# VectorE takes a period's halving or summing of gathered rows, and the normalization, ahead of the scan tick and the ranking piece

**Profiler page.** One profiled execution on the slowest core, in us unless ns is written; L12 is line 12 of the kernel. 1 busy time (PEld: TensorE's weight loads), 2 busy tenths in 40 slices (PEclk: granted clock), 3 DMA queues, 4 the chain that ended last, 5 costly groups with the idle time before them and its releaser, 6 DMA issues.

```text
span 5168.0 us, 63280 instructions
## 1 busy us (share of the span) xinstructions
PE 3458.3 (67%) x14840; PEld 2081.0 (40%) x14840; DVE 3716.8 (72%) x12857; ACT 2926.6 (57%) x7662; POOL 3709.9 (72%) x3654
## 2 busy tenths in 40 slices
PE   4234455568768857777778857777778746667767
PEld 2122223344445534444445434445444423334445
DVE  5698769987797698877788598877888867633322
ACT  4367536675574566575575476675585434444443
POOL 0277777777767677777777777777777777777774
PEclk6556565568869868879879968879879757668655
DMA  4255434442333353352343353352342222222221
GB/s 122 66 131 132 101 81 127 112 127 73 97 103 76 85 133 96 89 132 75 86 124 77 96 137 96 89 137 72 90 119 65 68 58 66 64 61 70 58 53 29
DMA packets 219524, 474.43 MB, mean 92 GB/s; under 512 B 76996, under 2 KB 89988, under 8 KB 218116
## 3 DMA queue, kind: packets, MB, share of 16 engines
q0 software_dynamic: 116736, 239.31, 18.1%
q1 hardware_dynamic: 102422, 231.08, 16.5%
HBM read 450.06 MB, written 20.05 MB: 91 GB/s over the span
## 4 chain that ended last, share of the span: by engine, by line
POOL 35%; DVE 20%; issue 18%; PE 16%; ACT 8%; DMA 1%; SPq 0%; DVEq 0%; POOLq 0%; ACTq 0%
POOL rows L707 35%; ACT rows L858 4%; PE small L1671 3%; PE acc L1567 2%; DVE wide L1084 2%; PE wide L1639 2%; PE s_bank L1579 2%; DVE e_ring L1131 1%; PE wide L1517 1%; DVE hot_f L1296 1%; PE wide L1502 1%; DVE wide L1066 1%; PE small L1655 1%; PE wide L1648 1%; DVE arena L1094 1%
## 5 line engine op out<-in xcount | busy, mean ns | idle before, releaser
L707 POOL DMA_INDIRECT rows<-in_tables,row_i x3648 | 3709.4, 1017 | 1396.7 <-issue 1395.2
L858 ACT ACTIVATE rows<-rows,weight 128x128 f32<-128x128 f32 x3648 | 1088.4, 389 | 286.4 <-DMA rows<-in_tables,row_i 286.2
L1579 PE MATMUL s_bank<-turned_parts,select 128*128 128x384 bf16 x1920 | 497.4, 375 | 261.1 <-ACT e_ring L802 260.1
L1567 PE MATMUL acc<-e_ring,t_ring 128*128 128x384 f32 x1280 | 631.3, 579 | 12.4 <-issue 8.5
L1639 PE MATMUL wide<-k_t,q_t 64*128 64x512 f32 (+3 forms) x960 | 495.7, 638 | 80.2 <-issue 61.0
L1671 PE MATMUL small<-rows,ident 128*128 128x128 f32 x2688 | 469.3, 347 | 103.9 <-DVE rows L1390 103.5
L1648 PE MATMUL wide<-ident,prob 128*128 128x128 f32 x1440 | 279.6, 339 | 350.9 <-ACT prob L844 350.4
L1671 PEld LDWEIGHTS small<-rows,ident 128*128 128x128 f32 x2688 | 451.0, 261 | 136.5 <-issue 135.2
L1131 DVE SCALAR_TENSOR_TENSOR e_ring<-m_bank,e_ring 128x384 f32<-128x384 f32 x640 | 353.0, 552 | 209.8 <-ACT e_ring L802 109.8
L1590 PE MATMUL m_bank<-turned_parts,select 128*128 128x384 bf16 x640 | 235.7, 368 | 368.4 <-DVE e_ring L1131 367.5
L1655 PEld LDWEIGHTS small<-k_and_v,prob_t 128*128 128x128 f32 x2880 | 431.5, 228 | 80.5 <-issue 52.9
(11 more groups left out here) (187 smaller groups left out, 5769.8 us busy)
## 6 DMA issues: line engine op xcount, KB each, us to landing
arena<-bc_rows SPq DMA_DIRECT2D x192, 384.0 KB
c_ring<-bc_rows SPq DMA_DIRECT2D x192, 384.0 KB
rows<-in_tables,row_i POOLq DMA_INDIRECT x3648
t_ring<-in_dense_tables SPq DMA_DIRECT2D x160, 256.0 KB
bc_rows<-bc_f SPq DMA_DIRECT2D x48, 384.0 KB
arena<-in_x SPq DMA_DIRECT2D x11, 1024.0 KB, 9.5
arena<-in_x SPq DMA_DIRECT2D x3, 896.0 KB, 12.7
out<-out_s SPq DMA_DIRECT2D x36, 32.0 KB
```

The costliest lines, as they stand in the source:

```text
L707: nc.gpsimd.indirect_dma_start(rows[:, i % SLOTS, j, :], None, tables, bass.IndirectOffsetOnAxis(ap=row_i[:, g % AHEAD, at:at + 1], axis=0 ...
L858: last = nc.scalar.mul(rows[:, at, j, :], rows[:, at, j, :], weight[:, g % AHEAD, h, j:j + 1])
L1567: nc.tensor.matmul(acc[:, 0:CH], t_ring[:, part % TABLE_SLOTS, done % TABLE_PART, :], e_ring[:, done % E_SLOTS, :], start=(c == 0), stop=( ...
L1579: mm = nc.tensor.matmul(s_bank[:, 0:CH], select[:, c, :], turned_parts[:, n % 2, d, i, :], start=(i == 0), stop=(i == 2))
```

**Timings so far.**

| | before |
|---|---|
| median of 3 executions | 5163.61 us |
| the profiled execution | 5169.87 us, span 5168.0 us |
| GpSimd (POOL) busy | 3709.9 us, 72% |
| VectorE (DVE) busy | 3716.8 us, 72% |
| TensorE (PE) busy | 3458.3 us, 67% |
| ScalarE (ACT) busy | 2926.6 us, 57% |
| shares in the chain that ended last | POOL 35%, DVE 20%, issue 18%, PE 16%, ACT 8% |
| halvings on VectorE (L1390) | 168, 1221 ns each |
| full sums on VectorE (L1398) | 60, 3635 ns each, from 3933.2 us on |
| longest idle time of GpSimd before a gather | 212.0 us |

**Task.**

```python
h = concatenate([tokens(x, W), txt], axis=1)                  # (4, 1152, 64)
# scan: 64 states x 64 channels per token
lam = exp(sigmoid(u @ W_lam.T + b_lam) * (-8 * softplus(A)))  # decay
bu = b * u * sqrt(1 - lam**2 + 1e-6)
state = associative_scan(lam, bu)                             # over the tokens
h = h + gelu(skip) * einsum(c, state) @ W_out.T
# attention over rows found by product keys
sim = einsum(q_pk, pk_keys)                                   # 2 x 64 keys per head
scores, idx = top_k(sim, 16); final, pk_idx = top_k(all_pairs(scores), 16)
weight = softmax(final)
k = einsum(weight, keys_table[ind]); v = einsum(weight, values_table[ind])
attn = softmax(causal(q @ k.T))
h = h + (attn @ v) @ Wo
```

**Patch.** On VectorE a period's `gap(i)` moves ahead of the interleaved scan tick and ranking pieces. In period 0 the gap is the normalization of the step before the last; in periods 1 and 4 it is the halving or the full sum of a gathered head; in the other periods it is empty. The row maxima, the dense mask operations and the plans of the other engines stay as they are.

```diff
                 for i, (ticks, dense, pieces, chores) in enumerate(periods):
                     for _, x in dense[:1]:
                         dense_tick(x)
+                    gap(i)
                     in_turn(scan_ticks(ticks), rank(pieces))
-                    gap(i)
                     if attending and i in (0, 3):
                         row_max(tt, old[i // 3])
                     for _, x in dense[1:]:
```

**Outcome.** Change in run time: +0.52%.

The changed kernel takes 5189.42 us (median of 5 executions, 5185.04 to 5195.59) against 5163.61 us (5158.28 to 5167.95) before: a ratio of 1.0052, with a 95% interval of 1.0037 to 1.0066. It is slower by about 26 us. The profiled executions have spans of 5187.5 us after and 5168.0 us before, 19.5 us apart.

A forecast was written before the change was run, and what follows sets the result against it. The prediction took GpSimd's single queue of gathers to bound the kernel. It summed 14 us saved less a few us of new waiting on VectorE to about 10 us, or 5,153 us, with a range of 5,110 to 5,195.

The forecast's parts named there:

- 14 us of saved waiting: From 1,400 to 2,000 us TensorE waited 14.0 us for halvings; little more than that could come off the path.
- a few us of new waiting: On VectorE, new waiting caused by the moved order, taken off the 14 us saved to leave about 10 us.
- What bounds the kernel: GpSimd, issuing 3,648 gathers of 1,017 ns each in one queue; VectorE's order matters only where GpSimd waits for a slot.
- Elsewhere GpSimd is never starved: Outside 1,400 to 2,000 us GpSimd does not lack free slots, so no gain or loss was counted there.
- the stalls from 1,400 to 2,000 us: GpSimd's waits for free slots there: about 73 us of real stalls, the pool the change can draw from.
- the 10 us gain on the path: From 1,400 to 2,000 us, 14 us saved less a few us of new VectorE waiting: about 10 us, or 5,153 us.
- The rows were mostly ready, the halving came late: From 1,400 to 2,000 us VectorE waited only 5.8 us for weighed rows, TensorE 14.0 us for halvings.
- The slower way: 25 halvings from 1,400 to 2,000 us each lose 2 to 3 us, adding some 60 us: 5,225 us; slower had chance 0.23.

**Why the prediction was wrong.**

The forecast was 5,153 us, about 10 us faster, as 14 us of saved waiting less a few us of new waiting; the kernel became 26 us slower. That 5189.42 us lies inside the stated 5,110 to 5,195 us is luck: no term of the sum leads there.

The main cause: in the later tiles VectorE now waits at the head of a period for ScalarE to end its weighing of the rows, which takes 4.8 us, and the scan tick and ranking piece that used to run meanwhile come after it. With only the halvings and sums of tiles 11 and later moved the kernel took 5189.27 us, as with the whole change (5189.42 us); with only the wait moved in those tiles, and no arithmetic, it took 5207.9 us, 40 us above the kernel before in the same runs. TensorE's wait for the masks of the dense heads from 2,000 to 2,900 us, 83.4 us before, was 98.0 and 99.8 us in these two kernels and 97.9 with the whole change; with the normalization alone moved it was 82.2, with the halvings of tiles 0 to 10 alone 86.2.

- **What bounds the kernel was right.** GpSimd's queue of gathers sets the time, and the order on VectorE matters only through its stalls. The whole difference of the two profiled executions, 19.5 us, is found there: 36.0 us more idle time, 16.3 us less time in gathers.
- **"Elsewhere GpSimd is never starved" was the step that failed.** It was read from the trace before and taken to hold after. The forecast looked for gains in the stalls from 1,400 to 2,000 us and counted none elsewhere; the loss came from 29 us of new stalls between 2,925 and 3,160 us. A stretch without stalls can still be near one: before, the slot of the 127th gathered head was free only 2.2 us ahead of the gather that reused it, and a gather that has to wait begins 0.8 us after its slot is free.
- **The gain was mis-sized.** In the old stretch of stalls TensorE's wait for halvings fell from 14.0 to 1.1 us, and the 10 us gain on the path that I put on that didn't come: GpSimd's idle time went from 194.2 to 195.6 us for four fewer gathers. The halvings of tiles 0 to 10 began 2.2 us sooner after the end of the weighing on average (1.25 us instead of 3.47), as forecast, but TensorE's sums, which free the slots, ended only 0.5 us sooner (8.17 instead of 8.72). With these halvings alone moved the time was 5171.7 us, the same as before within its interval. Over the span TensorE waits 93 us less for halvings and 82 us more for masks and ticks, which now come later; from 2,000 to 2,900 us, ahead of the new stalls, it waits 7.9 us less and 19.1 us more.
- **The new wait was mis-sized.** The prediction took off "a few us". VectorE's wait for weighed rows before halvings went from 99.0 to 200.2 us. From 2,000 to 3,300 us it grew by 30.6 us; the walk of the steps fell 8.2 us further behind between tiles 11 and 17, ahead of the stalls, and 23.7 us up to tile 20, and the slots filled.
- **"The rows were mostly ready, the halving came late" was drawn from the wrong stretch.** It rested on 5.8 us of waits in 1,400 to 2,000 us. From 2,000 to 3,300 us, before the change, VectorE already waited 44.5 us for weighed rows even with the halving behind tick and ranking, and TensorE only 17.5 us for halvings. In tiles 11 to 25 the halvings came only 0.9 us sooner after the weighing on average (0.30 us instead of 1.22), and TensorE's sums ended no sooner (6.53 us after it instead of 6.39).
- **The slower way named the right mechanism in the wrong place.** It said that a halving at the head waits for the weighing with tick and ranking behind it, but put 60 us on the old stretch of stalls, where the wait grew by only 11.4 us.
- The normalization, moved by the same edit, has no cost that the runs show: alone it gave 5169.22 us, a ratio of 1.0002 (0.9992 to 1.0011).

One thing stays open. The wait by itself costs more than the whole change, very likely because the halving then also comes later: TensorE waits 194.8 us for it instead of 103.5 where the wait is moved in all tiles. What the halving's own 1.2 us ahead of the tick would cost without any wait was not isolated by a run: with the weighing issued a period earlier the wait before halvings fell to 30.9 us, but the dense heads' mask then waited 382.1 us for ScalarE, and the kernel took 5255.09 us. The traces leave it little room, as the wait for masks was as long with the wait alone moved in the later tiles (99.8 us) as with the halvings moved there (98.0).

The Trainium skill, "Trainium Architecture — The Big Picture", section "Inside one NeuronCore", says that every engine has an instruction stream of its own and meets the others only at semaphores. This case's trace agrees: while VectorE sat 3.67 us at the halving's semaphore, the tick right behind it, which read nothing of the rows, did not start.

**What to carry to other kernels.**

Before an operation is moved to the head of its stretch of work, compare the end of what it waits for with the end of the work that it overtakes, for the same item in the trace: for the head looked at here, counted from the start of its weighing, the weighing ended after 4.8 us and the tick after 3.9, so the halving could not come sooner, and the tick came 4.9 us later. A stretch in which the bounding engine shows no stalls is not free of risk: measure how far ahead its buffers come free there (2.2 us at the narrowest), since this, not zero idle time, is the room for a slower walk. An order can cost nothing in one part of a program and much in another, and moving it in one half of the tiles at a time finds that with two kernels.

**What the runs showed of the hardware that was not expected.**

GpSimd's gathers were shorter in the profiled execution after the change: their mean went from 1,017 to 1,012 ns, 16.3 us in all, with the same 3,648 gathers and the same work on VectorE. Their length goes with what VectorE does meanwhile. In the kernel before, the 547 gathers beside no VectorE instruction took 0.94 us on average and the 291 that overlap a halving 1.24 us; the 200 that overlap a full sum, which has one input, took 0.94 us. Not every gather beside a halving is longer, but this one is, beside a halving and the multiply of a tick behind it:

```profile
2618.55 0.94 POOL L707 DMA_INDIRECT rows<-in_tables,row_i  x1 [0.30 <-issue]
...
2619.39 1.23 DVE L1390 TENSOR_TENSOR rows<-rows 128x1024 f32<-128x1024 f32 x1 [0.88 <-ACT rows L858]
...
2619.80 1.63 POOL L707 DMA_INDIRECT rows<-in_tables,row_i  x1 [0.30 <-issue]
...
2620.53 0.56 DVE L1066 TENSOR_TENSOR wide<-arena,u_t 128x384 f32<-128x384 f32 x1
...
2621.74 0.94 POOL L707 DMA_INDIRECT rows<-in_tables,row_i  x1 [0.30 <-issue]
```

The Trainium skill, "GPSIMD Engine Reference", section "Key points", says that GpSimd shares its SBUF interfaces with VectorE and contends with VectorE's instructions that have two SBUF inputs. The 1.63 us gather agrees with it, as the halving and the multiply beside it have two SBUF inputs each, and so do the means above. That the new order caused the 16.3 us is not shown: with the normalization alone moved the gathers were 10.1 us shorter too (3699.3 us), with the halvings in their old place.
